# Cross attention, head attention and a gated MLP in one kernel: last key turned by 32-blocks, head weights loaded inside the last cross turn, MLP weights in order of use, two buffers for the projection's rows

### Which function is being tuned?

```python
# x (64, 32, 512), ctx_1024 (64, 257, 512)
def _L0_xattn_ref(x, context, ...):          # 16 heads of 64
    xn = _layernorm(x, ln_gamma, ln_beta)
    q = (xn @ w_q)
    k, v = jnp.split(context @ w_kv, 2, axis=-1)
    attn = softmax(einsum('bqhd,bkhd->bhqk', q * SCALE, k))
    out = einsum('bhqk,bkhd->bqhd', attn, v).reshape(B, SQ, INNER)
    return (out @ w_out + b_out) * jnp.tanh(gate[0])

def _L0_attn_ref(e, W_Q, W_K, W_V):          # 16 heads of 32
    sK = softmax(swapaxes(K, -1, -2), axis=-1)
    tran_V = einsum('bldh,blhe->blde', sK, V)
    return einsum('blhd,blde->blhe', softmax(Q, axis=-1), tran_V)

def _L0_ffn_ref(x, w_gate, w_up, w_down):    # hidden 1536, int weights / 127
    return (silu(x @ wg.T) * (x @ wu.T)) @ wd.T

x = x + _L0_xattn_ref(_layernorm(x), ctx_1024, ...)
x = x + _L0_attn_ref(_layernorm(x), W_Q, W_K, W_V)
x = x + _L0_ffn_ref(_layernorm(x), w_gate, w_up, w_down)
```

### What does the change do?

- Last key: the last probabilities of the four batches of a turn are kept in one tile, turned by one VectorE transpose in 32x32 blocks and multiplied with a mask of the own batch into `last_p`; the last values are loaded by eight DMAs with the heads of one group in one block of 32 partitions. The TensorE transposes, their bank and ScalarE's copies are gone.
- Head attention's weights are loaded, rounded and subtracted in cross attention's last turn, into the space of `cT` and `fold`, through twelve slots in the space of `wk`, `q` and `raw_T`; VectorE and GpSimd take the low parts in turns.
- MLP weights come in the order of use; 8 of the 36 pieces are split before the first matmul, the rest six at a time in the first five steps of turn 0. The rows are loaded first.
- Query projection: split rows have two buffers, the next turn's rows are turned before the sixth pair, the loop over turns is unrolled, weights come by halves, and GpSimd subtracts their low parts.

```diff
--- before.py
+++ after.py
...
@@ -173,8 +155,8 @@
         w = s.pair("wq", [P, DC * inner])
         wsrc = wq.rearrange("(c p) n -> c p n", p=P)
         pieces = []
-        for c in range(DC):
-            for h in range(inner // dim):
+        for h in range(inner // dim):
+            for c in range(DC):
                 a = c * inner + h * dim
...
+        xT = [s.pair(f"xT{i}", [P, DC, N]) for i in range(2)]
         q = s.sb("q", [P, PAIRS, N])
...
@@ -229,76 +211,61 @@
         def _(pool):
             pool.memset(power[:, :], -0.5).then_inc(power_set, 1)
             pool.wait_ge(power_set, 1)
-            with pool.Fori(0, TURNS) as t:
+            for t in range(TURNS):
                 for k in range(2):
                     pool.wait_ge(var_ready.sem, var_ready.at(t, k + 1))
                     pool.tensor_tensor(rstd[:, :], shifted[:, :], power[:, :], ALU.pow).then_inc(rstd_done.sem, 1)
+                    if t == 0:
+                        for n in range(2) if k == 0 else range(2, len(pieces)):
+                            pool.wait_ge(weights.hi_done, n + 1)
+                            pool.tensor_tensor(pieces[n][2], weights.raw[n % weights.RING][:, :], f32(pieces[n][1]),
+                                               ALU.subtract).then_inc(weights.lo_done, 1)
 
         @block.vector
         def _(dve):
-            def norm_parts(t, ahead, chain):
-
...
+                norm_scale(dve, xn2, xn, moments, rstd, TT).then_inc(normed.sem, 1)
+
+            def split_x(t):
+                for c in range(DC):
+                    dve.wait_ge(turned.sem, turned.at(t, c + 1))
+                    dve.tensor_scalar(affine[:, c, :], ps[:, c, :], g[:, c:c + 1], b[:, c:c + 1],
+                                      ALU.mult, ALU.add).then_inc(affine_done.sem, 1)
                 for c in range(DC):
                     dve.wait_ge(xhi_done.sem, xhi_done.at(t, c + 1))
-                    dve.tensor_tensor(xT[1][:, c, :], affine[:, c, :], f32(xT[0][:, c, :]), ALU.subtract)\
+                    dve.tensor_tensor(xT[t % 2][1][:, c, :], affine[:, c, :], f32(xT[t % 2][0][:, c, :]), ALU.subtract)\
                         .then_inc(xlo_done.sem, 1)
-                for part in parts:
-                    part()
 
             dve.wait_ge(once, 48)
-            parts = norm_parts(0, 0, Chain(dve, dve_chain, 0, DVE_STEPS))
-            half = len(pieces) // 2
-            for n, part in enumerate(parts):
-                part()
...
 
         @block.scalar
         def _(act):
...
-                    act.dma_start(q_dram[:, 2 * m:2 * m + 2, bass.ds(t * N, N)], q[:, 2 * m:2 * m + 2, :])\
-                        .then_inc(q_stored[m].sem, 16)
-
+
+            def high_x(t):
                 for c in range(DC):
                     act.wait_ge(affine_done.sem, affine_done.at(t, c + 1))
-                    act.activation(xT[0][:, c, :], affine[:, c, :], ACT.Copy).then_inc(xhi_done.sem, 1)
+                    act.activation(xT[t % 2][0][:, c, :], affine[:, c, :], ACT.Copy).then_inc(xhi_done.sem, 1)
+
+            high_x(0)
+            for t in range(TURNS):
+                def store(m):
+
+                    act.wait_ge(q_done.sem, q_done.at(t, 2 * m + 2))
+                    act.dma_start(q_dram[:, 2 * m:2 * m + 2, t * N:t * N + N], q[:, 2 * m:2 * m + 2, :])\
+                        .then_inc(q_stored[m].sem, 16)
+
                 for j in range(PAIRS):
                     act.wait_ge(q_ready.sem, q_ready.at(t, j + 1))
                     if j % 2 == 0:
@@ -306,41 +273,42 @@
                     act.activation(q[:, j, :], ps[:, 4 + j % 4, :], ACT.Copy, scale=scale).then_inc(q_done.sem, 1)
                     if j % 2 == 0 and j > 0:
                         store(j // 2 - 1)
+                    if j == 5 and t + 1 < TURNS:
+                        high_x(t + 1)
                 store(PAIRS // 2 - 1)
             for done in q_stored:
...
+                    if t > 0:
+                        pe.wait_ge(affine_done.sem, affine_done.at(t - 1, c + 1))
                     for i in range(TT):
                         mm = pe.transpose(ps[:, c, i * P:(i + 1) * P], xn2[:, i, c * P:(c + 1) * P], ident[:, :])
                     mm.then_inc(turned.sem, 1)
 
-            def turn(t, more):
+            pe.wait_ge(once, 48)
+            turn_x(0)
+            for t in range(TURNS):
                 for j in range(PAIRS):
-                    if j >= 4:
+                    if t > 0 or j >= 4:
                         pe.wait_ge(q_done.sem, q_done.at(t, j - 3))
+                    if j == 5 and t + 1 < TURNS:
+                        turn_x(t + 1)
+                    if t == 0 and j % 4 == 0:
+                        pe.wait_ge(weights.lo_done, j + 4)
                     for c in range(DC):
                         if j == 0:
                             pe.wait_ge(xlo_done.sem, xlo_done.at(t, c + 1))
                         mm = three(pe, ps[:, 4 + j % 4, :], [a[:, c, j * P:(j + 1) * P] for a in wt],
-                                   [a[:, c, :] for a in xT], c == 0, c == DC - 1)
+                                   [a[:, c, :] for a in xT[t % 2]], c == 0, c == DC - 1)
                     mm.then_inc(q_ready.sem, 1)
-                    if j == PAIRS - 2 and more:
-                        turn_x(t, 1)
-
-            pe.wait_ge(once, 48)
-            turn_x(0, 0)
-            pe.wait_ge(weights.lo_done, len(pieces))
-            with pe.Fori(0, TURNS - 1) as t:
-                turn(t, True)
-            turn(TURNS - 1, False)
-
-
-def cross_attention(nc, ahead, ctx_nat, ctx_T, last_T, q_dram, v_dram, o_hi, o_lo, identity, heads):
+
+
...
@@ -361,27 +329,28 @@
     with ExitStack() as ctx:
         s = Scope(nc, ctx, "x")
         wk, w_v, q, raw_n, raw_T = ahead.wk, ahead.w_v, ahead.q, ahead.raw_n, ahead.raw_T
-        fold = s.pair("fold", [P, DC, GB, heads * SQ])
+        fold = hw.fold
         mix = s.sb("mix", [P, DC, GB, heads * SQ])
         cn = [s.pair(f"cn{i}", [P, KT, dim]) for i in range(2)]
-        cT = [s.pair(f"cT{i}", [P, DC, SKE]) for i in range(2)]
+        cT = hw.cT
         prob = s.sb("prob", [P, TILES, SKE])
         pT = [s.pair(f"pT{i}", [P, KT, heads * SQ]) for i in range(2)]
-        last_p = s.sb("last_p", [P, heads, GB, SQ])
-        last_v = s.sb("last_v", [P, inner // 2])
...
         negmax, total, share = s.sb("negmax", [P, TILES]), s.sb("total", [P, TILES]), s.sb("share", [P, TILES])
         ps = s.psum()
-        S_BANK, T_BANK, L_BANK, M_BANK = (0, 1, 2, 5), (3, 4), 5, (6, 7)
+        S_BANK, T_BANK, M_BANK = (0, 1, 2, 5), (3, 4), (6, 7)
...
+        w_loaded = [s.sem(f"w_loaded{i}") for i in range(RING)]
+        w_hi_done, w_lo_done = s.sem("w_hi_done"), [s.sem("w_lo_pool"), s.sem("w_lo_dve")]
         block = ctx.enter_context(nc.Block())
+
+        def w_low(eng, numbers):
+            for n in numbers:
+                eng.wait_ge(w_hi_done, n + 1)
+                eng.tensor_tensor(hw.pieces[n][2], slots[n % RING], f32(hw.pieces[n][1]), ALU.subtract)\
+                    .then_inc(w_lo_done[n % 2], 1)
 
         def of_head(a, h):
 
@@ -418,10 +398,12 @@
             def load_q(t, ahead):
                 sp.dma_start(q[:, :, :], q_dram[:, :, bass.ds((t + ahead) * P, P)]).then_inc(q_loaded.sem, 16)
 
-            def load_v(t, m):
-                sp.wait_ge(o_ready.sem, o_ready.at(t, m))
-                sp.dma_start(last_v[0:GB, :], v_dram[bass.ds(t * GB, GB), m * (inner // 2):(m + 1) * (inner // 2)])\
-                    .then_inc(v_loaded.sem, 16)
+            def load_v(t):
+                sp.wait_ge(o_ready.sem, o_ready.at(t, 0))
+                for g in range(HT):
+                    dst = last_v[g * SQ:g * SQ + GB, :].rearrange("b (i g e) -> b i g e", g=HT, e=HE)[:, :, g, :]
+                    src = v_dram[bass.ds(t * GB, GB), :].rearrange("b (i g e) -> b i g e", g=HT, e=HE)[:, :, g, :]
+                    sp.dma_start(dst, src).then_inc(v_loaded.sem, 16)
 
             def store_out(t, m):
...
+            def load_w(numbers):
+                for n in numbers:
+                    if n == 0:
+                        sp.wait_ge(fold_ready.sem, fold_ready.at(TURNS - 1, PAIRS))
+                    if n == PAIRS + 2:
+                        sp.wait_ge(Tlo_done.sem, Tlo_done.at(TURNS - 1, GB))
+                    if n >= RING:
+                        sp.wait_ge(w_lo_done[n % 2], (n - RING) // 2 + 1)
+                    sp.dma_start(slots[n % RING], hw.pieces[n][0]).then_inc(w_loaded[n % RING], 16)
+
             def turn(t, more):
-                load_v(t, 0)
+                load_v(t)
+                if not more:
+                    load_w(range(PAIRS + 2))
                 if more:
                     sp.wait_ge(fold_ready.sem, fold_ready.at(t, PAIRS))
                     load_q(t, 1)
@@ -441,19 +435,24 @@
...
@@ -486,7 +485,7 @@
                     pool.tensor_tensor(prob[:, i, 0:KT * P], prob[:, i, 0:KT * P],
```

(229 more changed lines are left out.)

61 lines of the change are left out of this document (25 added, 36 removed).

### Where does the old version spend its time?

The page is one execution under the profiler, slowest core; times in us unless marked ns, Lnnn a source line. Parts: engine busy times, 40 slices in busy tenths (PEclk is TensorE's granted clock), DMA queues, the critical chain, the costliest instruction groups (busy, mean ns, idle before and its releaser), DMA issues. The chain is left out here.

```text
span 2047.1 us, 37551 instructions
## 1 busy us (share of the span) xinstructions
PE 1917.0 (94%) x14352; PEld 1637.7 (80%) x14352; DVE 1044.0 (51%) x2009; ACT 704.1 (34%) x1414; POOL 523.0 (26%) x522
## 2 busy tenths in 40 slices
PE   5888999999999999999999999399999289999999
PEld 4768888888988898888889888388887278888887
DVE  6514554455445545544554554378888652323332
ACT  2224444444544444444445443211111231212111
POOL 0014335433533443353345334011111000000000
PEclk9999999999999999999999999699999699999999
DMA  6222223222331332232223311623331430101010
GB/s 238 102 83 82 79 67 103 75 77 75 95 91 51 103 93 72 72 103 72 67 87 93 93 52 52 208 80 94 95 93 46 148 111 1 61 0 61 0 42 21
DMA packets 165497, 165.54 MB, mean 81 GB/s; under 512 B 7312, under 2 KB 122640, under 8 KB 165456
## 3 DMA queue, kind: packets, MB, share of 16 engines
q1 hardware_dynamic: 161024, 156.33, 25.0%
q10 hardware_dynamic: 4432, 8.65, 1.1%
HBM read 131.14 MB, written 33.82 MB: 81 GB/s over the span
## 5 line engine op out<-in xcount | busy, mean ns | idle before, releaser
L486 POOL TENSOR_TENSOR x_prob<-x_prob,x_share 128x256 f32<-128x256 f32 x256 | 157.0, 613 | 663.7 <-DVE x_share L658 656.5
L82 PE MATMUL x_ps<-x_cT_hi,x_fold_hi 128*128 128x258 f32 x1024 | 298.2, 291 | 5.7 <-DVE x_fold_lo L682 5.7
L83 PE MATMUL x_ps<-x_cT_lo,x_fold_hi 128*128 128x258 f32 x1024 | 289.4, 283 | 0.0
L84 PE MATMUL x_ps<-x_cT_hi,x_fold_lo 128*128 128x258 f32 x1024 | 288.3, 282 | 0.0
L682 DVE TENSOR_TENSOR x_fold_lo<-x_ps,x_fold_hi 128x512 fp32r<-128x512 f32 x256 | 164.7, 686 | 142.3 <-ACT x_fold_hi L763 142.3
L675 DVE COPY x_mix<-x_ps 128x512 f32<-128x512 f32 x256 | 176.3, 689 | 92.1 <-PE x_ps L84 91.7
L82 PE MATMUL x_ps<-x_pT_hi,x_cn_hi 128*128 128x512 f32 x512 | 212.3, 415 | 0.0
L82 PEld LDWEIGHTS x_ps<-x_cT_hi,x_fold_hi 128*128 128x128 f32 x1024 | 194.1, 190 | 13.7 <-DVE x_fold_lo L682 8.7
L749 ACT ACTIVATE x_prob<-x_ps,x_negmax 128x257 f32<-128x257 f32 x256 | 122.0, 476 | 236.9 <-DVE x_negmax L653 236.9
L84 PE MATMUL x_ps<-x_pT_hi,x_cn_lo 128*128 128x512 f32 x512 | 202.8, 396 | 0.0
L83 PE MATMUL x_ps<-x_pT_lo,x_cn_hi 128*128 128x512 f32 x512 | 202.5, 396 | 0.0
(11 more groups left out here) (151 smaller groups left out, 3611.7 us busy)
## 6 DMA issues: line engine op xcount, KB each, us to landing
e_raw_T<-ctx_T SPq DMA_DIRECT2D x64, 514.0 KB, 3.8
e_raw_n<-ctx_nat SPq DMA_DIRECT2D x64, 512.0 KB, 3.4
q<-q_q ACTq DMA_DIRECT2D x16, 512.0 KB, 2.8
e_q<-q SPq DMA_DIRECT2D x16, 512.0 KB, 5.0
o_hi<-x_o_hi SPq DMA_DIRECT2D x32, 256.0 KB, 2.4
o_lo<-x_o_lo SPq DMA_DIRECT2D x32, 256.0 KB, 3.7
a_oT_hi<-o_hi SPq DMA_DIRECT2D x16, 512.0 KB, 4.4
a_oT_lo<-o_lo SPq DMA_DIRECT2D x16, 512.0 KB, 5.5
```

The costliest lines, as they stand in the source:

```text
L82: pe.matmul(out, lhs[0], rhs[0], start=start, stop=False)
L83: pe.matmul(out, lhs[0], rhs[1], start=False, stop=False)
L84: return pe.matmul(out, lhs[1], rhs[0], start=False, stop=stop)
L486: pool.tensor_tensor(prob[:, i, 0:KT * P], prob[:, i, 0:KT * P], share[:, i:i + 1].to_broadcast([P, KT * P]), ALU.mult)\
```

### How fast was the old version?

| what | value |
|---|---|
| time, median of 3 (range) | 2048.55 us (2045.08 to 2049.19) |
| profiled execution: own time, span | 2048.86 us, 2047.1 us |
| TensorE busy | 1917.0 us, 94% |
| VectorE busy | 1044.0 us, 51% |
| ScalarE busy | 704.1 us, 34% |
| GpSimd busy | 523.0 us, 26% |
| DMA | 165.54 MB, mean 81 GB/s |
| TensorE granted clock, 51 to 140 us (turns 1 to 3 of the projection) | 0.95 |
| the same, 1292 to 1340 us (start of head attention) | 0.69 |
| the same, 1604 to 1660 us (start of the MLP) | 0.62 |
| wait of TensorE in head attention for its first normalised rows (L967) | 8.6 us |

### What did the forecast say?

TensorE, busy for 94% of the span, was taken to bound the kernel. Transposes 28, projection 15, head attention 12 and feed-forward 12 sum to 67 us off 2048.6, so 1981 us, range 1968 to 1996 us.

### Faster or slower?

The edit saved 2.8% of the run time.

| | before | changed |
|---|---|---|
| time, median | 2048.87 us | 1990.62 us (1989.99 to 1991.07, 4 runs) |
| ratio to before (95% interval) | | 0.9722 (0.9711 to 0.9734) |
| span of the profiled execution | 2047.1 us | 1989.2 us |
| TensorE busy | 1917.0 us | 1890.2 us |
| TensorE idle (span less busy) | 130.1 us | 99.0 us |

The change takes 58 us off. Of the 57.9 us between the two profiled spans, 26.8 are busy time of TensorE and 31.1 its idle time.

The account below looks back on a forecast made before the run.

Parts of the forecast that it names:

- the spacing of the neighbouring transposes: Cross attention: the last key's 256 TensorE transposes go, at about 0.11 us each, 0.44 per batch, 28 us over 64 batches.
- VectorE's added steps: Cross turns: block transpose and product, some 1.4 us in each of 16 turns, stand where VectorE idles; counted as nothing.
- The danger that the prediction named: Cross turns: new VectorE steps and eight small loads delay TensorE over 4.5 us each; about 2056 us, chance of slower 0.03.
- Two buffers for the projection's rows: Query projection: removes three waits after the first turn, 8.7 us, plus about 4.5 us of matmuls at the low clock.
- an earlier start of the projection: Query projection: first turn starts some 2 us earlier because GpSimd takes the weights' low parts.
- Head weights in the last cross turn: Head attention's start: first wait from 22.2 to about 14 us, first normalised rows from 8.6 to about 4.5; 12 us.
- MLP weights in order of use: Feed-forward start: 8 instead of 24 pieces before the first matmul, 11 us less on VectorE, rows first; 12 us.

### Why it got faster, and why by 58 and not 67 us

**The main cause** is TensorE time in cross attention. The kernel before turned the last key's probabilities with four narrow TensorE transposes per batch, 256 in all. With four idle transposes per batch of the same form put back into the changed kernel, where nothing waits for them, it took 2018.2 us against 1990.6, and the cross stage was back at 1096.0 us from 1068.8. With the last key's part alone in the kernel before, 2018.2 us against 2048.2. So 27 to 30 of the 58 us are these transposes. A stationary operand of four columns made them hardly cheaper than full ones: 27.2 us over 256 is 0.106 us each, and full ones, eight in 0.79 to 0.87 us up to the next group of matmuls, take 0.10 to 0.11 us. The prediction had counted 28 us from the spacing of the neighbouring transposes; the stage got 27.4 us shorter.

The other three parts were not run alone. What they gave is read from the waits and the stages of the two traces.

**VectorE's added steps cost TensorE nothing**, as forecast. They take 1.0 us per turn (1.4 forecast), where VectorE had 0.81 us of idle time before each of the following fold steps, and its idle time before the folds' low parts fell by as much, from 142.3 to 125.5 us over 16 turns; TensorE's wait for the folds stayed 5.7 us over 15 turns. The danger that the prediction named, over 4.5 us lost per cross turn to these steps and the eight small loads, didn't come: the stage got 27.4 us shorter.

**Two buffers for the projection's rows**: forecast 13 us (three waits and the matmuls at a low clock behind them), measured 12.8 us from the first transpose of the projection to the first of the cross stage. Three waits of 2.9 us are gone, and with them the stretches at the low clock: behind two of them the granted clock had averaged 0.57 (55 to 59 us) and 0.72 (84 to 88 us), falling to the lower of its two levels, 1.2 GHz, after the engine had stood still; in the changed kernel it reads 1.00 from 51 to 110 us.

**The step that failed: an earlier start of the projection.** The prediction moved the subtractions for the weights' low parts (2 x 2.5 us on VectorE) to GpSimd and let them cost nothing there; TensorE would start 2 us earlier. It started 2.9 us later, at 24.8 us. VectorE's scaling of the rows took 3.80 and 5.68 us beside GpSimd's subtractions in place of 1.91 us each, 5.7 us more. VectorE's timeline in the kernel before shows that less than 5.0 us was to be had by taking the subtractions away:

```profile
10.02 2.50 DVE L116 SCALAR_TENSOR_TENSOR q_wq_lo<-q_raw,q_wq_hi 128x512 fp32r<-128x512 f32 x4
12.44 1.91 DVE L156 TENSOR_SCALAR q_xn<-q_xin,q_moments,q_rstd 128x512 f32<-128x512 f32 x4
...
19.80 1.91 DVE L156 TENSOR_SCALAR q_xn<-q_xn,q_moments,q_rstd 128x512 f32<-128x512 f32 x4
```

No wait for GpSimd's `q_rstd` stands before the scalings, since the subtractions covered it. In the changed kernel VectorE waits 1.20 and 1.13 us there, and comes from its last step on the moments to the scaling in 1.37 and 1.29 us in place of 2.50 and 2.49. So the move took 2.3 us off the way to the first transpose and not 5.0; VectorE's first step came 0.4 us earlier, and 5.7 less 2.3 less 0.4 is about the 2.9 us by which TensorE started later. With the subtractions back on VectorE the scaling was 1.91 us twice, TensorE started at 21.5 us, and the kernel took 1988.2 us against 1990.6. So five of the nine missing microseconds are here, at the size the stage shows: the 2 us forecast and the 2.9 us lost. The Trainium skill, page "SBUF — State Buffer", section "Who interferes with whom", says that VectorE and GpSimd share one read and one write port by an exclusive lock, that VectorE's `tensor_scalar` can take it in its fast mode, and that a VectorE instruction with two SBUF inputs contends with GpSimd's reads. The trace agrees: the scalings were stretched beside GpSimd's subtractions, and so were, in the last cross turn, VectorE's own weight subtractions (two SBUF inputs), from 0.68 us to as much as 1.79 us, as in these lines of the changed kernel's timeline:

```profile
1245.88 2.97 POOL L382 TENSOR_TENSOR w_space_lo<-e_wk,w_space_hi 128x512 fp32r<-128x512 f32 x2 [6.38 <-ACT w_space_hi L784]
1245.92 1.79 DVE L382 TENSOR_TENSOR w_space_lo<-e_q,w_space_hi 128x512 fp32r<-128x512 f32 x1
...
1249.32 0.68 DVE L382 TENSOR_TENSOR w_space_lo<-e_wk,w_space_hi 128x512 fp32r<-128x512 f32 x1
```

**Head weights in the last cross turn**: forecast 12 us, measured 10.5. The wait at head attention's start fell by 6.7 us (8 forecast) and the one for its first normalised rows by 4.5 (4 forecast). Two small gains came with them in this stretch: a wait of 0.7 us for the last values is gone, and so are four narrow transposes (0.4 us). The load and split of 20 pieces was hidden but for two waits in the last turn, 1.4 and 0.8 us, where VectorE's copies of the mixture stood behind stretched weight subtractions:

```profile
1234.90 1.78 DVE L382 TENSOR_TENSOR w_cT_lo<-e_wk,w_cT_hi 128x512 fp32r<-128x512 f32 x1
...
1236.60 0.68 DVE L669 COPY x_mix<-x_ps 128x512 f32<-128x512 f32 x1
...
1237.33 0.50 PE L82 MATMUL x_ps<-x_pT_hi,x_cn_hi 128*128 128x512 f32 x1 [1.43 <-DVE x_mix L669]
```

These 2.2 us are more than the 1.5 us that this term fell short.

**Not forecast: head attention itself is 4.2 us slower.** The prediction put this at nothing. 3.7 us are 17.27 in place of 17.00 us per tile, because each of 60 512-column matmuls comes about 0.005 us later, without any wait; 0.5 us is the first tile. It goes with this stage's new layout: with the last key's part alone in the kernel before a tile stayed at 17.00 us, and with the projection's subtractions back on VectorE in the changed kernel at 17.27. With the changed kernel's buffers shifted by 32 or 64 bytes a tile stayed at 17.27, and with head attention's buffers shifted by 32 bytes in the kernel before it stayed at 17.00, so the address modulo 64 bytes doesn't set it. Which trait of the new layout does is open; that it is the layout at all is argued from what else stayed the same (same instructions, patterns, banks and traffic), not shown.

**MLP weights in order of use**: forecast 12 us, measured 12.7 us to the first matmul of the gate product and 1.6 us after it. Its two waits fell from 21.7 and 11.9 us to 17.3 and 3.7. The first product had waited for 24 pieces and then waited for 8; the remaining 28, split six at a time between VectorE's steps of turn 0, cost TensorE no wait that the list shows.

Added up: 27.4 + 12.8 - 2.9 + 10.5 - 4.2 + 12.7 + 1.6 = 57.9 us. Against the forecast sum of 67 us, 4.9 us are lost to the late start of the projection, 4.2 to slower matmuls in head attention and 1.5 to the head stage's start; the narrow transposes and the two buffers gave 0.8 less than forecast together, the MLP 2.3 more.

### What carries over to other kernels?

Where one engine is busy for nine tenths of the span, count every small operation on it by the spacing to its neighbour, whatever its operands' size: the narrow transposes were worth half of this gain, and moving them to an engine with slack was free. Before work goes to an idle GpSimd, look at what VectorE does in the same microseconds; eight subtractions moved away from VectorE were 5.0 us of its work, but they had covered its waits for GpSimd, so the move saved 2.3 us and cost 5.7 us. Work on an engine that stands where it would wait anyway is cheaper than its duration. Loads and splits of weights go into the last turn of the stage before, or in the order of use into the first turn of their own stage, but the time of the steady turns has to be compared afterwards as well.

### What did the runs show of the hardware that wasn't expected?

- Matmuls of 512 columns on the split operands (fp32r) come at more than one spacing at full clock with no wait: 0.2335 us in the projection and the mixing products of both kernels, 0.227 in the MLP of both, and in head attention 0.2275 before and 0.232 after the change. Shifts of 32 and 64 bytes left those of the projection and of the changed head attention where they were, as 32 bytes did in the head attention of the kernel before; the MLP's buffers were not shifted. In both kernels the faster spacing belongs to the stages whose buffers don't lie beside the ones that the projection loads ahead for cross attention. The cause is open.
- A transpose with 4 stationary columns costs TensorE 0.106 us, one with 128 columns 0.10 to 0.11 us.
- VectorE's scaling of four 128x512 rows goes from 1.91 us to 5.68 us beside GpSimd's subtractions.
